# Attention stage in row strips, two heads per PSUM bank, channel sum as a tree on GpSimd

## The chip, the cores and the metric

The kernel runs on one core of one Trainium2 chip. The metric is device time in microseconds, the median of runs. Engines are named as the profile does: PE is TensorE (PEld its weight loads), DVE is VectorE, ACT is ScalarE, POOL is GpSimd.

## What is computed

A macaron block over 32 batches of 256 tokens of 128 features: half a feed-forward stage, attention, half a feed-forward stage. The change is in the attention. There are 16 heads of 8 features. For each of 16 "wavelength" channels Q and K of a head are scaled by a cosine, the scores go through a softmax of their own, and the outputs of the channels are summed with weights:

```python
def wl_step(acc, wl):
    cpm, iw = wl
    m = cpm[None, :, None, None]
    Qw = Q * m
    Kw = K * m
    scores = jnp.einsum('bhqd,bhkd->bhqk', Qw, Kw) * SCALE
    scores = scores * jnp.cos(KERR * scores * scores)
    attn = jax.nn.softmax(scores, axis=-1)
    out = jnp.einsum('bhqk,bhkd->bhqd', attn, V)
    return (acc + out * iw, None)
acc, _ = jax.lax.scan(wl_step, acc0, (cos_pm, interference_weights))
combined = acc / WL_CHANNELS
combined = combined.transpose(0, 2, 1, 3).reshape(B, S, E)
return jnp.einsum('bse,ef->bsf', combined, Wo) + bo
```

The factor with KERR is 1 in fp32 for scores within a bound. The kernel works that bound out at run time and takes the fast attention phase where it holds, as it does here. A channel then differs from another only in the scale of one exponential, so the scores of a head are made once and exponentiated 16 times.

## The kernel before

**Stages.** `load_phase` brings in inputs and derives `chan_scale` (the 256 scales) and small constants. `norm_phase` and `ffn_phase` come before and after attention (suffixes a and c); the change does not touch them. `attention_phase` is the long one.

**Tiling.** `BODIES` is 32: 8 quads of 4 batches by 4 groups of 4 heads. A body has `N_CELLS` = 32 cells, a cell being two channels of one head: two exponentials of 128x2048 (four batches by two key halves by 256 queries, `st` to `ex`) on ScalarE (L757), then the weighted sum `pv` on TensorE (L829), eight matmuls in four column groups, one for each batch, into one PSUM bank. Column `HD` of V is 1 and gives the sum of the softmax. VectorE transposes the bank in 32x32 blocks into `turned` (L943); after the 8 cells of a head `post` divides, weighs by the channel's weight and sums over channels (L905 to L915).

**Units.** Everything else of TensorE is cut into units of one PSUM bank, four slots in turn: "k" and "q" project, "v" projects V, "nat" makes scores with queries on partitions, of which VectorE takes the negative maximum of each row into `peak` (L874), "peak" transposes the maxima so that they can be added to Q, "st" makes scores with keys on partitions, which VectorE copies to `st` (L889), "turn" transposes the finished attention and "wo" multiplies it by Wo. A head's scores are one matmul of the whole 128 rows: heads sit in strips of 32 rows, and K is stored four times, each with the rows of other heads masked to zero (`km`, L861).

**Order.** It is written out. `cells(first, last)` says which units stand ahead of each cell's weighted sum: in a body the st units of its last head (cells 0, 1), turn and wo of the body before (2, 3), and for the body after k, q, v (4, 5, 6), sixteen nat units, two a cell (7 to 14), peak (15), st of its first three heads (16 to 19, 24, 25). TensorE and VectorE follow that list in order, VectorE with a transpose after each cell. `PROLOGUE` holds the units of the first body. ScalarE starts the exponentials of cell m when `pv_ready` says that cell m - 2 has been summed, since `ex` holds two cells:

```python
if w % 2 == 0 and not (isinstance(i, int) and i == 0 and j == 0 and w < 4):
    act.wait_ge(pv_ready, m - 1)
```

GpSimd stages inputs for a body and, once, adds the output's bias to x (L734).

## Time and profile before

| | us |
|---|---|
| median of 3 runs | 4153.64 (4153.03 to 4155.62) |
| span of the profiled execution | 4150.9 |
| ScalarE busy | 3914.3 (94%) |
| TensorE busy | 3493.6 (84%) |
| VectorE busy | 2515.6 (61%) |
| GpSimd busy | 175.1 (4%) |
| first start and last start of an exponential | 244.4, 3971.4 |

The span runs from the first to the last instruction of one profiled execution; the times of the runs are separate executions. The page groups instructions by line, engine, operation and tile. Busy time counts time covered by at least one instruction of the group, the mean is that of one, so where instructions overlap the mean is above busy time over number. A matmul in fp32 leaves two records. Lines are those of the kernel printed above.

### The profile page before, as it was taken

What the parts mean: (1) busy time and instruction counts of PE and PEld (TensorE: products, weight loads), DVE (VectorE), ACT (ScalarE), POOL (GpSimd) and SP (SyncE); (2) the same over time, 40 slices, a digit from 0 to 9 for tenths busy, and PEclk for the clock granted to TensorE, in tenths of its full rate; (3) what the DMA queues carried; (4) which work ended last, traced back from release to release, by engine and by line L of the source; (5) the groups of instructions that cost most, each with busy time, mean ns of one, the idle gap of its engine ahead of it and who ended that gap; (6) DMA issues with size and microseconds to landing.
All of it is one profiled execution on the core that took longest, in us unless ns stands there. A gap on an engine that the chain in (4) does not pass through costs nothing. (4 is left out here: it accounts for less than half of the span.)

```text
span 4150.9 us, 66255 instructions
## 1 busy us (share of the span) xinstructions
PE 3493.6 (84%) x23502; PEld 1521.4 (37%) x23502; DVE 2515.6 (61%) x3829; ACT 3914.3 (94%) x2432; POOL 175.1 (4%) x206
## 2 busy tenths in 40 slices
PE   6798888898888888888888888889888888889658
PEld 3353333333333333333333333334333333333124
DVE  4666665566666655566665655566665656566346
ACT  5569999999999999999999999999999999999965
POOL 2420000000000000000000000000000000000012
PEclk9899999999999999999999999999999999999979
DMA  2000000000000000000000000000000000000001
GB/s 57 1 1 1 1 0 0 0 0 0 0 0 0 0 0 0 0 0 0 0 0 0 0 0 0 0 0 0 0 0 0 0 0 0 0 0 0 1 1 41
DMA packets 17051, 10.67 MB, mean 3 GB/s; under 512 B 240, under 2 KB 16624, under 8 KB 17008
## 3 DMA queue, kind: packets, MB, share of 16 engines
q1 hardware_dynamic: 17008, 10.10, 0.9%
q8 instruction: 26, 0.43, 0.0%
q14 instruction: 17, 0.14, 0.0%
HBM read 5.91 MB, written 4.19 MB: 2 GB/s over the span
## 5 line engine op out<-in xcount | busy, mean ns | idle before, releaser
L757 ACT ACTIVATE ex<-st 128x2048 f32<-128x2048 f32 x2048 | 3711.6, 1896 | 53.4 <-DVE st L889 36.1
L829 PE MATMUL att_psum<-ex,v_now 128*32 128x512 f32 x16384 | 1969.9, 598 | 538.4 <-ACT ex L757 538.4
L943 DVE STREAM_TRANSPOSE turned<-att_psum 128x512 f32<-128x512 f32 x1024 | 729.2, 712 | 1222.2 <-PE att_psum L829 1219.2
L829 PEld LDWEIGHTS att_psum<-ex,v_now 128*32 128x32 f32 x16384 | 427.7, 109 | 1690.7 <-ACT ex L757 892.8
L789 PE MATMUL att_psum<-km,qs 128*128 128x256 f32 x2048 | 510.2, 393 | 3.5 <-DVE km L861 3.5
L801 PE MATMUL att_psum<-qs,km 128*128 128x256 f32 x2048 | 508.8, 392 | 1.0 <-DVE qs L879 1.0
L789 PEld LDWEIGHTS att_psum<-km,qs 128*128 128x128 f32 x2048 | 369.7, 190 | 252.1 <-issue 207.9
L801 PEld LDWEIGHTS att_psum<-qs,km 128*128 128x128 f32 x2048 | 368.4, 189 | 250.0 <-issue 182.8
L874 DVE TENSOR_REDUCE peak<-att_psum 128x2 f32<-128x512 f32 x512 | 345.7, 686 | 80.2 <-PE att_psum L789 80.2
L889 DVE COPY st<-att_psum 128x512 f32<-128x512 f32 x512 | 330.2, 675 | 18.7 <-PE att_psum L801 18.7
L911 DVE TENSOR_TENSOR weighed<-turned,gain 128x1024 f32<-128x1024 f32 x128 | 250.4, 1956 | 4.4
L861 DVE TENSOR_SCALAR km<-att_psum,params,gp 128x512 f32<-128x512 f32 x256 | 187.0, 803 | 10.5 <-PE att_psum L778 10.5
L915 DVE TENSOR_REDUCE att<-weighed 128x64 f32<-128x1024 f32 x128 | 156.2, 1220 | 4.4
L726 POOL COPY gp<-groups 128x325 f32 (+1 forms) x31 | 14.2, 460 | 3382.4 <-DVE v_next L870 3382.4
L778 PE MATMUL att_psum<-rows,gp 128*128 128x512 f32 x256 | 129.3, 629 | 5.0 <-DVE rows L853 5.0
L905 DVE RECIPROCAL gain<-turned 128x128 f32<-128x128 f32 x128 | 122.0, 953 | 4.4
L778 PEld LDWEIGHTS att_psum<-rows,gp 128*128 128x128 f32 x256 | 44.4, 193 | 90.1 <-issue 77.3
L940 DVE COPY v_now<-v_next 128x1024 f32<-128x1024 f32 x31 | 21.5, 694 | 89.4 <-PE att_psum L829 89.4
L813 PEld LDWEIGHTS att_psum<-wo_now,att_t 32*128 32x128 f32 x512 | 61.0, 191 | 30.3 <-DVE att_t L893 30.3
L781 PEld LDWEIGHTS att_psum<-gp,rows 128*128 128x128 f32 x512 | 59.6, 191 | 26.5 <-DVE km L861 26.0
L813 PE MATMUL att_psum<-wo_now,att_t 32*128 32x128 f32 x512 | 67.2, 281 | 1.8 <-DVE att_t L893 0.8
L781 PE MATMUL att_psum<-gp,rows 128*128 128x32 f32 x512 | 63.0, 277 | 0.0
(142 smaller groups left out, 1372.3 us busy)
## 6 DMA issues: line engine op xcount, KB each, us to landing
x<-in_x_dram SPq DMA_DIRECT2D x8, 512.0 KB, 7.5
out_dram<-x SPq DMA_DIRECT2D x4, 1024.0 KB, 5.1
groups<-in_groups_dram SPq DMA_DIRECT2D x1, 650.0 KB, 7.0
params<-in_params_dram SPq DMA_DIRECT2D x1, 632.0 KB, 6.5
early<-in_early_dram SPq DMA_DIRECT2D x1, 392.0 KB, 3.4
```

The costliest lines, as they stand in the source:

```text
L757: nc.scalar.activation(ex[:, w % 4].rearrange("p b k q -> p (b k q)"), st[:, j].rearrange("p b q -> p (b q)"), ACT.Exp, scale=scale).then_ ...
L778: ins = nc.tensor.matmul(bank, w, rows[:, k * BANK:(k + 1) * BANK], start=True, stop=True)
L789: ins = nc.tensor.matmul(bank[:, qc * SEQ:(qc + 1) * SEQ], qs[:, b, qc * P:(qc + 1) * P], km[:, j, b, :], start=(qc == 0), stop=(qc == 1), ...
L801: ins = nc.tensor.matmul(bank[:, kc * SEQ:(kc + 1) * SEQ], km[:, j, b, kc * P:(kc + 1) * P], qs[:, b, :], start=(kc == 0), stop=(kc == 1), ...
L813: ins = nc.tensor.matmul(bank[:, t * P:(t + 1) * P], att_t[:, 2 * k + t // 2, (t % 2) * P:(t % 2 + 1) * P], wo_now[:], start=(t == 0), sto ...
L829: ins = nc.tensor.matmul(psum[STRIP * b:STRIP * (b + 1), PV + c % 4, :], v_now[:, b, kc, j, :], ex[:, 2 * (c % 2):2 * (c % 2) + 2, b, kc, ...
L861: ins = nc.vector.tensor_scalar(km[:, j, 2 * k:2 * k + 2, :], bank.rearrange("p (b q) -> p b q", b=2), col(p, "strip_mask", j, 1), gp[:, G ...
L874: ins = nc.vector.tensor_reduce(peak[:, b, :, STRIP * j:STRIP * j + 1], bank.rearrange("p (c q) -> p c q", c=2), AX.X, ALU.max, negate=True)
L889: ins = nc.vector.tensor_copy(st[:, j, b, :], bank)
L911: nc.vector.tensor_tensor(weighed[:].rearrange("p c d w -> p w c d"), turned[:, :, :, 0:HD], gain[:, 1, :, :].rearrange("p w (c o) -> p w ...
L915: nc.vector.tensor_reduce(att[:, :, j * HD:(j + 1) * HD], weighed[:], AX.X, ALU.add).then_inc(post_step, 1)
L943: nc.vector.transpose(turned[:, 2 * pair:2 * pair + 2].rearrange("p w c s -> p (w c s)"), psum[:, PV + c % 4, :]).then_inc(pv_used, 1)
```

## The change

**Layout.** Scores of a head use only its strip of 32 rows of `qs` and `km`; K is evacuated once, with the bias column GKA, into one `km`. A "burst" takes the place of two units and fills two banks: for a pair of heads ("st", "nat") four matmuls that alternate between the pair's strips, each strip with a bank of its own. There are two slots of two banks, and VectorE evacuates 128x1024 at once.

**Two heads per bank.** A cell is still two channels of one head, but cells alternate between the heads of a pair. V of the second head has its 8 columns behind the 9 of the first, so both accumulate into one bank, and VectorE transposes once for two cells. `sum` columns come at 8 and 17.

**Channel sum.** After four transposes VectorE takes the reciprocal of the sums; `fold` on GpSimd weighs, multiplies 64 blocks of 16 in place and adds halves three times (32, 16, 8 blocks), the second half-pair adding onto `att`. VectorE waits for `folded` before it reuses `turned`.

**Order.** `plan_of` replaces `cells`: st of the second pair in cells 0 to 3; k, q, v in 4, 5, 6; turn and wo in 7, 8; nat in 10 to 13 and 17 to 20; peak in 22; st of the first pair in 24 to 27. Transposes come two to three cells after their sums. V of each pair is copied in turn (`stage_v`).

**Rest.** The output's bias is a 33rd row of Wo, against a row of `att_t` that holds 1/4. A passage that computes exponentials on VectorE is there but unused: `OFFLOADED` is empty. `load_phase` computes `chan_bits` for it.

```diff
-            plan[4] += [("k", 0), ("k", 1)]
-            plan[5] += [("q", 0), ("q", 1)]
-            plan[6] += [("v", 0), ("v", 1)]
-            for n in range(16):
-                plan[7 + n // 2] += [("nat", (n // 4, n % 4))]
-        plan[15] += [("peak", 0), ("peak", 1)]
...
+        plan[4].append(("k", 0))
+        plan[5].append(("q", 0))
+        plan[6].append(("v", 0))
+        for n in range(PAIRS * BPQ):
+            plan[(10, 11, 12, 13, 17, 18, 19, 20)[n]].append(("nat", (n // BPQ, n % BPQ)))
+        plan[22].append(("peak", 0))
...
+OFFLOADED = {}
...
-                        for qc in range(2):
-                            ins = nc.tensor.matmul(bank[:, qc * SEQ:(qc + 1) * SEQ], qs[:, b, qc * P:(qc + 1) * P],
-                                                   km[:, j, b, :], start=(qc == 0), stop=(qc == 1), skip_group_check=True)
+                        for qc in range(2):
+                            for jj in range(HPP):
+                                strip = slice((h * HPP + jj) * STRIP, (h * HPP + jj + 1) * STRIP)
+                                ins = nc.tensor.matmul(psum[:, slot + jj, qc * SEQ:(qc + 1) * SEQ],
+                                                       qs[strip, b, qc * P:(qc + 1) * P], km[strip, b, :],
+                                                       start=(qc == 0), stop=(qc == 1), skip_group_check=True)
...
+                            if not (isinstance(i, int) and m < 2):
+                                act.wait_ge(cell_done, m - 1)
...
+                    for kc in range(2):
+                        for b in range(BPQ):
+                            ins = nc.tensor.matmul(psum[STRIP * b:STRIP * (b + 1), PV + (c // HPP) % 4, :],
+                                                   v_now[:, b, kc, h * HPP + jj, :],
+                                                   ex[:, 2 * jj:odd + 1:odd - 2 * jj, b, kc, :],
+                                                   start=(jj == 0 and kc == 0), stop=(jj == 1 and kc == 1))
+                    ins.then_inc(cell_done, 1)
...
+                    for k, n8 in enumerate((32, 16)):
+                        pool.wait_ge(fold_step, n + 2 + k)
+                        nc.gpsimd.tensor_tensor(flat[:, 0:n8, 0:HPP * V1 - 1], flat[:, 0:n8, 0:HPP * V1 - 1],
+                                                flat[:, n8:2 * n8, 0:HPP * V1 - 1], ALU.add).then_inc(fold_step, 1)
...
+                    group = i * WL + g
+                    dve.wait_ge(cell_done, group * HPP + HPP)
+                    if g % 4 == 0 and not zero(group):
+                        dve.wait_ge(folded, i * 4 + g // 4)
```

The first place is TensorE in the loop, from the first nat unit on. L789 is the nat matmul (x4 two units), L829 the weighted sum. Before:

```order
L789 MATMUL att_psum<-km,qs 128x256 x4
L822 ISA
L829 MATMUL att_psum<-ex,v_now 32x512 x8
L772 REGISTER_ALU
L789 MATMUL att_psum<-km,qs 128x256 x2
L772 REGISTER_ALU
L789 MATMUL att_psum<-km,qs 128x256 x2
L822 ISA
L829 MATMUL att_psum<-ex,v_now 32x512 x8
L772 REGISTER_ALU
L789 MATMUL att_psum<-km,qs 128x256 x2
```

In the changed kernel L874 is the nat matmul and L921 the weighted sum, here from cell 9 to cell 12 of the loop:

```order
L921 MATMUL att_psum<-ex,v_now 32x512 x8
L874 MATMUL att_psum<-km,qs 128x256 x4
L909 REGISTER_ALU
L916 REGISTER_ALU
L921 MATMUL att_psum<-ex,v_now 32x512 x8
L849 REGISTER_ALU
L874 MATMUL att_psum<-km,qs 128x256 x4
L909 REGISTER_ALU
L921 MATMUL att_psum<-ex,v_now 32x512 x8
L849 REGISTER_ALU
L874 MATMUL att_psum<-km,qs 128x256 x4
L909 REGISTER_ALU
```

The same four matmuls stand ahead of a sum, in one burst under one wait, and in two runs of four cells instead of one of eight.

The second place is the end of a head's channels in the loop: on VectorE before,

```order
L943 STREAM_TRANSPOSE turned<-att_psum 128x512
L905 RECIPROCAL gain<-turned 128x128
L906 REGISTER_ALU
L907 TENSOR_TENSOR gain<-gain,iw 128x128
L910 REGISTER_ALU
L911 TENSOR_TENSOR weighed<-turned,gain 128x16x64
L914 REGISTER_ALU
L915 TENSOR_REDUCE att<-weighed 128x8x8
```

and now, on VectorE,

```order
L1051 STREAM_TRANSPOSE turned<-att_psum 128x512
L1054 REGISTER_ALU
L1056 RECIPROCAL sums<-turned 128x128
L951 REGISTER_ALU
L974 TENSOR_REDUCE peak<-att_psum 128x2x2
L951 REGISTER_ALU
L974 TENSOR_REDUCE peak<-att_psum 128x2x2
```

with the rest on GpSimd, which had held only the two staging copies there:

```order
L759 ISA
L761 TENSOR_TENSOR gain<-sums,iw 128x128
L764 ISA
L767 TENSOR_TENSOR turned<-turned,gain 128x64x2x8
L770 REGISTER_ALU
L771 TENSOR_TENSOR turned<-turned 128x32x17
L770 REGISTER_ALU
L771 TENSOR_TENSOR turned<-turned 128x16x17
L773 REGISTER_ALU
L777 REGISTER_ALU
L779 TENSOR_TENSOR att<-turned 128x8x16
```

The weighing and the sum over channels have left VectorE; on GpSimd each step stands behind the one before, and the next staging copies stand behind a fold.

The third place is TensorE's prologue. Before:

```order
L778 MATMUL att_psum<-rows,gp 128x512 x4
L781 MATMUL att_psum<-gp,rows 128x32 x8
L789 MATMUL att_psum<-km,qs 128x256 x32
L794 MATMUL att_psum<-params,peak 128x128 x8
L801 MATMUL att_psum<-qs,km 128x256 x28
L829 MATMUL att_psum<-ex,v_now 32x512 x8
L801 MATMUL att_psum<-qs,km 128x256 x4
```

L860, L864, L874, L880 and L889 are the same kinds of work now:

```order
L860 MATMUL att_psum<-rows,gp 128x512 x4
L864 MATMUL att_psum<-gp,rows 128x32 x8
L874 MATMUL att_psum<-km,qs 128x256 x32
L880 MATMUL att_psum<-params,peak 128x128 x8
L889 MATMUL att_psum<-qs,km 128x256 x20
L921 MATMUL att_psum<-ex,v_now 32x512 x8
L889 MATMUL att_psum<-qs,km 128x256 x4
L921 MATMUL att_psum<-ex,v_now 32x512 x8
```

Of the st matmuls, 28 stood ahead of the first weighted sum and 20 do now.

## Rows read from the trace of the kernel before

**Rows 1.** The page, part 1: busy us (share of the span) and instructions of each engine.

```profile
PE 3493.6 (84%) x23502; PEld 1521.4 (37%) x23502; DVE 2515.6 (61%) x3829; ACT 3914.3 (94%) x2432; POOL 175.1 (4%) x206
```

**Rows 2.** L757 in whole and four windows: duration min/median/max, first and last start.

```profile
L757 ACT ACTIVATE ex<-st x2048: 1888/1893/1916, 244.4 to 3971.4; 128x2048 f32<-128x2048 f32 x187
...
L757 ACT ACTIVATE ex<-st x65: 1888/1894/1913, 478.0 to 594.5; 128x2048 f32<-128x2048 f32 x65
...
L757 ACT ACTIVATE ex<-st x65: 1889/1892/1897, 3856.2 to 3971.4; 128x2048 f32<-128x2048 f32 x65
...
L757 ACT ACTIVATE ex<-st x19: 1892/1893/1894, 478.0 to 510.4; 128x2048 f32<-128x2048 f32 x19
...
L757 ACT ACTIVATE ex<-st x16: 1892/1904/1913, 510.4 to 538.7; 128x2048 f32<-128x2048 f32 x16
```

**Rows 3.** Timeline of TensorE in cells 31, 0, 7 and 8: start, us, instruction, idle before.

```profile
476.33 1.92 PE L829 MATMUL att_psum<-ex,v_now 128*32 128x512 f32 x16 [1.68 <-ACT ex L757]
479.93 1.92 PE L829 MATMUL att_psum<-ex,v_now 128*32 128x512 f32 x16 [1.68 <-ACT ex L757]
...
509.82 1.92 PE L829 MATMUL att_psum<-ex,v_now 128*32 128x512 f32 x16
511.67 1.99 PE L789 MATMUL att_psum<-km,qs 128*128 128x256 f32 x8
513.60 1.92 PE L829 MATMUL att_psum<-ex,v_now 128*32 128x512 f32 x16
```

**Rows 4.** The page, part 5: busy us and mean ns of one, idle before.

```profile
L829 PE MATMUL att_psum<-ex,v_now 128*32 128x512 f32 x16384 | 1969.9, 598 | 538.4 <-ACT ex L757 538.4
...
L801 PE MATMUL att_psum<-qs,km 128*128 128x256 f32 x2048 | 508.8, 392 | 1.0 <-DVE qs L879 1.0
...
L801 PEld LDWEIGHTS att_psum<-qs,km 128*128 128x128 f32 x2048 | 368.4, 189 | 250.0 <-issue 182.8
```

**Rows 5.** Timeline of all engines from the start of attention to its first sums.

```profile
209.49 6.27 PE L778 MATMUL att_psum<-rows,gp 128*128 128x512 f32 x8 [5.02 <-DVE rows L853]
...
220.93 11.42 PE L789 MATMUL att_psum<-km,qs 128*128 128x256 f32 x44 [3.46 <-DVE km L861]
...
222.45 0.69 DVE L874 TENSOR_REDUCE peak<-att_psum 128x2 f32<-128x512 f32 x1 [1.26 <-PE att_psum L789]
...
236.71 0.69 DVE L874 TENSOR_REDUCE peak<-att_psum 128x2 f32<-128x512 f32 x1 [0.17 <-PE att_psum L789]
...
240.79 0.69 DVE L889 COPY st<-att_psum 128x512 f32<-128x512 f32 x1 [1.29 <-PE att_psum L801]
...
244.44 7.31 ACT L757 ACTIVATE ex<-st 128x2048 f32<-128x2048 f32 x4 [36.13 <-DVE st L889]
...
254.23 1.91 ACT L757 ACTIVATE ex<-st 128x2048 f32<-128x2048 f32 x1 [2.48 <-PE att_psum L829]
```

**Rows 6.** Busy time, granted clock, DMA share and GB/s in one stretch.

```profile
3900.00:3920.00 20.00, 10.26 (x88) 2.37 (x92) 5.49 (x9) 20.00 (x12) 0.00 (x0) 1.00 0.00 0
```

**Rows 7.** Timeline of VectorE after the last exponential.

```profile
3975.34 0.72 DVE L943 STREAM_TRANSPOSE turned<-att_psum 128x512 f32<-128x512 f32 x1 [2.88 <-PE att_psum L829]
3976.09 0.95 DVE L905 RECIPROCAL gain<-turned 128x128 f32<-128x128 f32 x1
...
3979.33 1.22 DVE L915 TENSOR_REDUCE att<-weighed 128x64 f32<-128x1024 f32 x1
...
3987.16 0.69 DVE L899 TENSOR_TENSOR x<-x,att_psum 128x512 f32<-128x512 f32 x1 [1.02 <-PE att_psum L813]
```

**Rows 8.** Groups of GpSimd, shapes apart: busy us, mean ns, idle before.

```profile
L256 POOL TENSOR_SCALAR ln_normed_a_next<-x,ln_rstd_a_next,ln_shift_a_next 128x128 f32<-128x128 f32 x40 | 29.4, 750 | 25.1 <-DVE ln_shift_a_next L232 25.1
...
L256 POOL TENSOR_SCALAR normed_a<-x,ln_rstd_a,ln_shift_a 128x128 f32<-128x128 f32 x40 | 17.8, 457 | 25.1 <-DVE ln_shift_a L232 25.1
...
L734 POOL TENSOR_TENSOR x<-x,params 128x8192 f32<-128x8192 f32 x1 | 17.5, 17489 | 0.0
```

**Rows 9.** Timeline of VectorE after the load stage.

```profile
17.50 1.64 DVE L215 BATCH_NORM_STATS2 ln_stats_a<-x 128x6 f32<-128x128 f32 x8 [7.86 <-PEq L74]
```

More of the change, by code:

```diff
@@ L620, in _ @@
                 sp.wait_ge(stored, 16 * 4)
-N_CELLS = HPG * WL // 2
 BODIES = QUADS * GROUPS
-def cells(first, last):
-    plan = [[] for _ in range(N_CELLS)]
-    plan[0] += [("st", (3, 0)), ("st", (3, 1))]
-    plan[1] += [("st", (3, 2)), ("st", (3, 3))]
+PAIRS, HPP = 2, 2
+PAIR_CELLS = HPP * WL // 2
+CELLS = PAIRS * PAIR_CELLS
+V1 = HD + 1
+OFFLOADED = {}
+PASSES = 7
+ACT_PAIR = 2 * PAIR_CELLS - len(OFFLOADED)
+SLOTS = 4 + (1 if OFFLOADED else 0)
+EXP_TOP = 64 * 2 ** 23
+MANTISSA, ONE_BITS, EXPONENT = 0x007FFFFF, 0x3F800000, 0x7F800000
@@ new lines, in plan_of, with place @@
+        plan[22].append(("peak", 0))
+        for b in range(BPQ):
+            plan[24 + b].append(("st", (0, b)))
+    return plan
+PROLOGUE = ([("k", 0), ("q", 0), ("v", 0)] + [("nat", (n // BPQ, n % BPQ)) for n in range(PAIRS * BPQ)] +
+            [("peak", 0)] + [("st", (0, b)) for b in range(BPQ)])
+BURSTS_FIRST = sum(len(c) for c in plan_of(True, False))
+BURSTS = sum(len(c) for c in plan_of(False, False))
+assert len(PROLOGUE) % 2 == 0 and BURSTS_FIRST % 2 == 0 and BURSTS % 2 == 0
+def place(kind, k, first, last):
+    return [x for c in plan_of(first, last) for x in c].index((kind, k))
@@ new lines, in _, with body @@
+                stage(1, PROLOGUE.index(("v", 0)) + 1)
+                def body(i, first, last):
+                    if not first:
+                        fold(i - 1, 3, False)
+                    if first:
+                        stage(2, bursts_before(0) + place("v", 0, True, False) + 1)
+                    for half in range(3):
+                        fold(i, half, first, last)
+                body(0, True, False)
+                with pool.Fori(1, BODIES - 2) as i:
+                    fold(i - 1, 3, False)
+                    stage(i + 2, bursts_before(i) + (place("v", 0, False, False) + 1))
+                    for half in range(3):
+                        fold(i, half, False)
@@ L848, in _ @@
+                for u, kind in enumerate(("turn", "wo")):
+                    burst(kind, 0, n0 + u, 2 * (u % 2), BODIES, False, False)
         @block.vector
```

455 lines of the change are left out of this document (267 added, 188 removed).

## Prediction

> **What bounds the kernel now.** The page gives ScalarE as the busiest engine, 3914 of 4150.9 us [rows 1], nearly all of it in one line, the 2048 exponentials of 128x2048 of L757. Busy and idle time don't say whether they could run closer together, because one exponential of 1.89 us overlaps the next: a wait shorter than the overlap shows as no idle time. So I read starts. The stage runs from the first start at 244.4 us to the last at 3971.4 [rows 2] plus 1.89: 3728.9 us. In one full body of the loop (64 exponentials) 65 starts span 478.0 to 594.5 us, 1.820 us each. In the last body, which projects nothing for a next one, 65 starts span 3856.2 to 3971.4, 1.800 each. Within the full body the first 19 starts (478.0 to 510.4) are 1.800 apart, and the next 16 (510.4 to 538.7) 1.887 [rows 2]. ScalarE alone therefore needs 1.800, and something adds 1.3 us to each full body.
>
> TensorE's rows say what. A cell is two exponentials, 3.60 us. With nothing else queued, two weighted sums (L829) start at 476.33 and 479.93, 3.60 apart, waiting for ScalarE. With two units of scores between them they start at 509.82 and 513.60, 3.78 apart, without a wait, and the score units start 1.85 us after the sum [rows 3]. So a weighted sum takes 1.85 us of TensorE and two score units 1.93, and such a cell is 0.18 us too long for ScalarE. The kernel puts wo, the units of k, q and v, and then sixteen nat units into cells 3 to 14 in a row. TensorE falls behind, and `act.wait_ge(pv_ready, m - 1)` makes the exponentials follow. It may be late by a margin first: the sum of 509.82 could have begun at 478.0 + 1.8 + 8 x 3.60 = 508.6 plus 0.1 for handing on, so it is 1.1 us late, and the starts stretch from the next cell on. I take **1.06 us** as the margin.
>
> **Term 1, the exponentials.** Their number, size and line stay, two to a cell, with the same wait. What changes is what lies between the weighted sums. A burst makes scores of two heads in two row strips, as many matmul records as two units before. Bursts stand in cells 0 to 3, 10 to 13, 17 to 20 and 24 to 27. Even if a burst costs the old 1.93 us, four cells make TensorE late by 4 x 0.18 = 0.7 us, below 1.06, and each empty cell gives back 1.75. Only cells 0 to 6, where k, q and v follow, reach 7 x 0.18 = 1.25 us, 0.2 over the margin. If two strips run side by side, a burst is half of 1.93 plus what the change of form costs: I take 1.1 us, and nothing is late. That parts of the array overlap is in the rows: L829, in four column groups, has records of 598 ns, of which 1969.9/16384 = 120 ns are busy time of their own, a fifth; L801, one matrix at a time, has 392 ns against 248 [rows 4]. Row strips are not in this trace; I go by the nearest row, L829, and keep 1.93 us as the other end. So all 2048 run at 1.800: 2047 x 1.800 + 1.89 = 3686.5 us, **42.4 us less**. Of that 31 x 1.3 = 40 is the queue above; 2.5 is the wait at 254.23 us [rows 5], where TensorE had score units of three more heads to finish ahead of its first sum; these leave the prologue. It is the spreading that earns the 42; the strips make it safe.
>
> The clock could spoil this, as TensorE gets more idle. But in 3900 to 3920 us, with only weighted sums and 10.26 of 20 us busy, the granted clock is 1.00, the level of 2.4 GHz [rows 6]. I charge nothing.
>
> **Term 2, the start.** From TensorE's first work at 209.49 us to the first exponential at 244.44 [rows 5] lies the prologue. Before, the projections run in 6.27 us, K is evacuated in eight masked copies, and scores begin at 220.93; the 16 nat units have their maxima from 222.45 to 236.71 + 0.69. After, K is evacuated once, and scores can begin when v is done, near 217.9. A VectorE pass of 128x1024 takes 1.22 us [rows 7] and between the maxima lie 0.17 us, so a burst costs VectorE 1.39; from the first at 219.1 eight end near 230.2. From the last maximum to the first copy (237.40 to 240.79) it was 3.4; with an addition twice as wide 3.9. Four copies add 3 x 1.39 + 1.22: the first exponential comes near **239.7, 4.7 us earlier**. If TensorE does not overlap strips, each of twelve bursts is 1.93 instead of 1.39, 6.5 more, and this is a loss of 2. GpSimd's new memsets are of one row and four of 128x8, and lie before v's evacuation.
>
> **Term 3, the end.** After the last transpose VectorE divides (3976.09), weighs and sums; attention is ready at 3979.33 + 1.22 = 3980.55 [rows 7]. After, the reciprocal stays, until 3977.04, and GpSimd folds: products of 128 and 1024 elements, sums of 544, 272, 128 and 128, 2224 in all. Its addition of 8192 took 17.49 us, 2.13 ns an element [rows 8], so they cost 4.7 us; an operation of 128 elements takes 0.457 us where 0.27 would follow, so 0.2 to 0.4 us of fixed cost for each of six: 7.1 us as the high side, and 0.4 for handing on. Attention is ready near 3984.5, 4.0 us later. The last transposes and Wo go in one burst each instead of two halves that overlapped evacuation; two passes of 128x1024 on the path cost 1.3 us more. **5.3 us later** in all; 2.5 is the other end.
>
> The Trainium skill, GPSIMD Engine Reference (Performance versus the Vector engine), has an addition of 2048 fp32 elements at 4497 ns on GpSimd and 2293 on VectorE, and keeps elementwise work on VectorE. The 2.13 ns an element above agrees; by its figures the fold would be an estimated 4.9 us and this term 3.1.
>
> **The fold inside the loop: nothing, up to 13 us.** `turned` is reused, so VectorE waits for `folded` before the first transpose of each quarter, and behind that wait stand the evacuations of later bursts, for which TensorE waits. The tightest place is the fourth fold. In cell 2 the sum (1.9 us), a burst (1.1), its copy (1.2), the transpose (0.7) and the reciprocal (1.0) bring VectorE to 6 us after the cell's start; TensorE wants its turn burst 20 us after it, with q still to be evacuated. That leaves 13 us; 7.1 fits. VectorE can slow GpSimd: the same 128x128 operation took 457 ns in one stage and 750 in another [rows 8], a factor 1.64, and 11.6 still fits. Four folds take 28 to 46 of a body's 115 us. VectorE gets lighter (half the transposes, one copy of K, no weighing).
>
> **Edits at nothing.** The output's bias was one operation on GpSimd beside the prologue; it becomes a 33rd row of Wo in matmuls of the same columns. The product chan_bits adds one small VectorE operation to the load stage, before 7.86 us of VectorE's idle time [rows 9]. No DMA is added.
>
> **Sum.** -42.4 - 4.7 + 5.3 = -41.8 us. The profiled span is 4150.9 us, 2.7 below the median 4153.64. So 4109.1 profiled and **4112 us** as a median.
>
> **Rivals.**
> *Strips don't overlap, their weight loads stay hidden.* 0.2 us a body is 6 us, and the start loses 6.5: 4124. For it: no row has strips. Against: L829.
> *Slower: strips serialize with their loads.* If a load of 0.19 us [rows 4] waits for the matmul of the other strip, a burst is 8 x (0.19 + 1.93/8) = 3.4 us, and each of its 16 cells 1.65 us too long. Less the margin at each of four groups that is 22.6 us a body; with 24 us in the prologue 4112 + 31 x 22.6 + 24 = 4840. It decides from a burst of 2.06 us, where 16 x 0.31 + 0.5 for k, q, v less four margins give the old 1.3 us back: only 0.13 above the old units.
> *Slower: the fold.* Each us above 13 costs 31 us; a fold of 16 us, over twice my sum, gives 4112 + 93 = 4205.
> *No change.* Other waits, or GpSimd's new traffic, stretch ScalarE by the same 1%: 4150. Against: no row shows ScalarE slowed but by a wait.
>
> The Trainium skill, TensorE: Matmul & The Clock Gate (Part 3, packing small matmuls), says that matmuls in different row strips run at once, four of them measured 3.07 times as fast. By it a burst is the short one, the main case. No row here can show it; the overlap of L829's column groups speaks for it.
>
> **Chances.** Forecast: 0.74. Strips not overlapping, 4124: 0.12. Serialized loads: 0.04. Fold above 13 us: 0.03. No change: 0.04. Below 4101: 0.03. The predicted time is the first. Its own range is 4105 to 4119 (start, end and the clock's phase in the feed-forward stages by 3 each way); to hold 8 in 10 it takes in the second case with its spread: 4101 to 4130. A measurement can tell about 0.2%, 8 us, from no change. Faster 0.89, same 0.04, slower 0.07.
>
> **What the changed profile would show.** Term 1: 65 starts of a full body span 115.2 us, and L921's sums stay 3.60 apart in cells with a burst. Overlap: the busy time of the score matmuls is near 130 ns a record instead of 250. Term 2: first exponential near 239.7. Term 3: from the last exponential's end to the last addition into x 19.8 us instead of 14.6. Fold: 6 to 8 us from the reciprocal, and no wait of VectorE for GpSimd with TensorE behind it. The prediction is wrong if exponentials stretch in cells 10 to 13 or 17 to 20, or wait for TensorE in cells 7 to 9.

## The result, and the profile after

The changed kernel takes **4114.25 us** (median of 4 runs, 4111.5 to 4117.07) against 4153.44 (4 runs) for the kernel before: a ratio of 0.9906, with a 95% interval of 0.9892 to 0.9921. The forecast was 4112 with a range of 4101 to 4130, and its main case's own range, 4105 to 4119, holds the result too. The profiled span is 4111.7 us, 39.2 less than the 4150.9 of before.

The page of the changed kernel, part 1 (busy us, share, instructions), answers to [rows 1]. ScalarE is still the bound, with as much work. VectorE has lost 986 us, TensorE 396, and GpSimd has 662 more.

```profile
PE 3098.0 (75%) x23502; PEld 1144.0 (28%) x23502; DVE 1529.6 (37%) x2102; ACT 3889.5 (95%) x2432; POOL 836.7 (20%) x913
```

The exponentials of the changed kernel (L838), in whole and for one full body, as in [rows 2] (count, duration min/median/max, first and last start). The second line holds one start ahead of the body, which ends with the start at 589.7: 65 intervals from 472.7, 1.800 us each, where the body of before had 1.820.

```profile
L838 ACT ACTIVATE ex<-st x2048: 1887/1892/1913, 241.6 to 3928.7; 128x2048 f32<-128x2048 f32 x187
...
L838 ACT ACTIVATE ex<-st x66: 1887/1892/1901, 472.7 to 589.7; 128x2048 f32<-128x2048 f32 x66
```

TensorE's timeline of the changed kernel answers to [rows 3]: start, us, instruction, idle time before it and what ended it. Between two sums stands a burst of one block's scores for two heads. The sums' starts are 3.78, 3.42 and 3.68 apart, 3.63 on average (3.60 over a longer stretch), and TensorE waits for ScalarE ahead of each. Before, two units in a cell took 1.93 us and nobody waited.

```profile
474.62 1.92 PE L921 MATMUL att_psum<-ex,v_now 128*32 128x512 f32 x16 [1.60 <-ACT ex L838]
476.48 1.13 PE L889 MATMUL att_psum<-qs,km 32*128 32x256 f32 x8
478.40 1.92 PE L921 MATMUL att_psum<-ex,v_now 128*32 128x512 f32 x16 [0.79 <-ACT ex L838]
480.25 1.13 PE L889 MATMUL att_psum<-qs,km 32*128 32x256 f32 x8
481.82 1.92 PE L921 MATMUL att_psum<-ex,v_now 128*32 128x512 f32 x16 [0.44 <-ACT ex L838]
...
485.50 1.92 PE L921 MATMUL att_psum<-ex,v_now 128*32 128x512 f32 x16 [0.69 <-ACT ex L838]
```

The page's part 5 (busy us and mean ns of one, then idle time before) answers to [rows 4]. The sums cost what they did and wait longer for ScalarE (894.1 us instead of 538.4). The score matmuls have records of 406 ns but only 294.0/2048 = 144 ns of busy time each, where L801 had 248: the two strips run side by side.

```profile
L921 PE MATMUL att_psum<-ex,v_now 128*32 128x512 f32 x16384 | 1973.1, 599 | 894.1 <-ACT ex L838 894.1
...
L889 PE MATMUL att_psum<-qs,km 32*128 32x256 f32 x2048 | 294.0, 406 | 1.4 <-DVE qs L979 1.4
```

The timeline of the end answers to [rows 7]. The fold is the stretch on GpSimd (POOL) from 3934.37 to 3940.2 us, 5.8 us, and the last addition into x ends at 3948.58, 18.0 us after the last exponential (14.6 before).

```profile
3934.37 0.40 POOL L761 TENSOR_TENSOR gain<-sums,iw 128x128 f32<-128x128 f32 x1 [23.42 <-DVE sums L1056]
3934.86 2.01 POOL L767 TENSOR_TENSOR turned<-turned,gain 128x1024 f32<-128x1024 f32 x1
3936.94 2.21 POOL L771 TENSOR_TENSOR turned<-turned 128x544 f32<-128x544 f32 x2
3939.23 0.47 POOL L781 TENSOR_TENSOR turned<-turned 128x128 f32<-128x128 f32 x1
3939.77 0.44 POOL L784 TENSOR_TENSOR att<-att,turned 128x128 f32<-128x128 f32 x1
3940.36 1.87 PE L895 MATMUL att_psum<-params,att 128*32 128x128 f32 x8 [7.84 <-POOL att L784]
...
3947.36 1.22 DVE L995 TENSOR_TENSOR x<-x,att_psum 128x1024 f32<-128x1024 f32 x1 [3.89 <-PE att_psum L901]
```

Where the 39.2 us went, by differences of the two traces:

| stretch | before | after | difference | forecast |
|---|---|---|---|---|
| span's start to first exponential | 244.44 | 241.64 | -2.80 | -4.7 |
| first exponential to the last one's end | 3728.87 | 3688.90 | -39.97 | -42.4 |
| from there to the last addition's end | 14.55 | 18.03 | +3.48 | +5.3 |
| the rest | | | +0.07 | 0 |
| sum | | | -39.2 | -41.8 |

The first row flatters the change. Of its 2.80 us, 1.4 lie ahead of attention: its first matmul starts at 208.05 us instead of 209.49. In the runs below whose code is the same up to there it starts anywhere from 208.1 to 211.6 us, so this is a difference between executions. From that matmul to the first exponential it is 33.59 us instead of 34.94, a gain of 1.35 where 4.7 were forecast. The second row falls short by 2.4.

The timeline of the changed kernel shows a reason that the prediction doesn't have. The same sixteen matmuls of a weighted sum take 3.64 and 3.48 us in the first two cells and 1.92 from the third on:

```profile
245.41 3.64 PE L921 MATMUL att_psum<-ex,v_now 128*32 128x512 f32 x16 [3.71 <-ACT ex L838]
...
250.99 3.48 PE L921 MATMUL att_psum<-ex,v_now 128*32 128x512 f32 x16
...
255.46 1.92 PE L921 MATMUL att_psum<-ex,v_now 128*32 128x512 f32 x16
```

And the table of windows (length, TensorE's busy time and records, granted clock, DMA share, GB/s) has the clock fall to 0.50, the level of 1.2 GHz, behind the first nat bursts and rise at the end of the second sum:

```profile
218.00:221.00 3.00, 2.61 (x18) 0.84 0.00 0
221.00:224.00 3.00, 3.00 (x16) 0.50 0.00 0
...
251.00:254.00 3.00, 3.00 (x18) 0.50 0.00 0
254.00:257.00 3.00, 3.00 (x28) 0.97 0.00 0
```

In the kernel before, the same count of nat matmuls, over all 128 rows, runs from 220.93 us without a pause too. There the clock is low for 3.4 us and back at 1.00 among them:

```profile
221.00:224.00 3.00, 3.00 (x9) 0.59 0.00 0
...
227.00:230.00 3.00, 3.00 (x15) 1.00 0.00 0
```

### The profile page after: what moved, and what is told of

It is laid out like the page before. It is cut to its first block and busy times, and to the rows that moved or that the text cites. A ratio compares the mean times of both kernels' runs of the same rounds, so it can differ in the third digit from the quotient of the medians.

```text
span 4111.7 us, 63163 instructions
## 1 busy us (share of the span) xinstructions
PE 3098.0 (75%) x23502; PEld 1144.0 (28%) x23502; DVE 1529.6 (37%) x2102; ACT 3889.5 (95%) x2432; POOL 836.7 (20%) x913
## 5 line engine op out<-in xcount | busy, mean ns | idle before, releaser
L838 ACT ACTIVATE ex<-st 128x2048 f32<-128x2048 f32 x2048 | 3686.7, 1893 | 36.9 <-DVE st L986 34.7
L921 PE MATMUL att_psum<-ex,v_now 128*32 128x512 f32 x16384 | 1973.1, 599 | 894.1 <-ACT ex L838 894.1
L921 PEld LDWEIGHTS att_psum<-ex,v_now 128*32 128x32 f32 x16384 | 433.1, 109 | 2079.2 <-issue 1140.0
L986 DVE COPY st<-att_psum 128x1024 f32<-128x1024 f32 x256 | 313.5, 1225 | 853.2 <-PE att_psum L889 853.2
L974 DVE TENSOR_REDUCE peak<-att_psum 128x4 f32<-128x1024 f32 x256 | 313.8, 1226 | 799.5 <-PE att_psum L874 799.4
L1051 DVE STREAM_TRANSPOSE turned<-att_psum 128x512 f32<-128x512 f32 x512 | 359.3, 707 | 214.9 <-POOL att L779 111.9
L889 PE MATMUL att_psum<-qs,km 32*128 32x256 f32 x2048 | 294.0, 406 | 1.4 <-DVE qs L979 1.4
L874 PE MATMUL att_psum<-km,qs 32*128 32x256 f32 x2048 | 292.5, 404 | 0.5 <-DVE peak L974 0.5
L771 POOL TENSOR_TENSOR turned<-turned 128x544 f32<-128x544 f32 (+1 forms) x256 | 276.6, 1081 | 20.1
L767 POOL TENSOR_TENSOR turned<-turned,gain 128x1024 f32<-128x1024 f32 x128 | 259.6, 2028 | 10.0
L889 PEld LDWEIGHTS att_psum<-qs,km 32*128 32x128 f32 x2048 | 178.1, 187 | 227.8 <-issue 211.1
L874 PEld LDWEIGHTS att_psum<-km,qs 32*128 32x128 f32 x2048 | 177.0, 186 | 223.6 <-issue 207.9
L860 PE MATMUL att_psum<-rows,gp 128*128 128x512 f32 x256 | 129.2, 629 | 5.0 <-DVE rows L947 5.0
L1056 DVE RECIPROCAL sums<-turned 128x128 f32<-128x128 f32 x128 | 122.1, 954 | 4.4
L860 PEld LDWEIGHTS att_psum<-rows,gp 128*128 128x128 f32 x256 | 44.4, 193 | 90.0 <-issue 57.9
```

The costliest lines, as they stand in the source:

```text
L767: nc.gpsimd.tensor_tensor(both, both, gain[:].rearrange("p w c (j o) -> p (w c) j o", o=1) .to_broadcast([P, 64, HPP, HD]), ALU.mult).then ...
L771: nc.gpsimd.tensor_tensor(flat[:, 0:n8, 0:HPP * V1 - 1], flat[:, 0:n8, 0:HPP * V1 - 1], flat[:, n8:2 * n8, 0:HPP * V1 - 1], ALU.add).then_ ...
L838: nc.scalar.activation(ex[:, 2 * jj + k].rearrange("p b k q -> p (b k q)"), st[:, h, jj].rearrange("p b q -> p (b q)"), ACT.Exp, scale=sca ...
L860: ins = nc.tensor.matmul(psum[:, slot + t, :], w, rows[:, t * BANK:(t + 1) * BANK], start=True, stop=True)
L874: ins = nc.tensor.matmul(psum[:, slot + jj, qc * SEQ:(qc + 1) * SEQ], qs[strip, b, qc * P:(qc + 1) * P], km[strip, b, :], start=(qc == 0), ...
L889: ins = nc.tensor.matmul(psum[:, slot + jj, kc * SEQ:(kc + 1) * SEQ], km[strip, b, kc * P:(kc + 1) * P], qs[strip, b, :], start=(kc == 0), ...
```

## Experiments

Three questions were open: which part of the change earns the 40 us in the loop, how near the fold is to its limit, and whether the low clock in the prologue is what the prologue and the first body lack. A fourth came up on the way: ScalarE is now the only bound, and VectorE is 63% idle, so can VectorE take exponentials over? "Body" below is the mean distance between the first exponentials of two following bodies, worked out from their starts, without the first body; a body of 64 exponentials without a wait is 115.20 us.

**1. Spreading alone, in the kernel before.** Strips, fold and everything else stay as they were; the nat units go into cells 7 to 17, one and two in turn, instead of two each in cells 7 to 14.

```
-            plan[7 + n // 2] += [("nat", (n // 4, n % 4))]
-        plan[15] += [("peak", 0), ("peak", 1)]
+            plan[7 + (2 * n + 2) // 3] += [("nat", (n // 4, n % 4))]
+        plan[18] += [("peak", 0), ("peak", 1)]
...
-            plan[16 + b // 2] += [("st", (0, b))]
-            plan[18 + b // 2] += [("st", (1, b))]
+            plan[19 + b // 2] += [("st", (0, b))]
+            plan[21 + b // 2] += [("st", (1, b))]
```

> The kernel before, with nothing but the list of cells changed: the sixteen nat units go into cells 7 to 17, one and two in turn, instead of two each in cells 7 to 14; peak goes to cell 18, st of the first two heads to 19 to 22. Whole-array scores, masked K, post on VectorE all stay. Theory Q (the exponentials stretched because TensorE fell behind in an unbroken run of cells 0.18 us too long): the stretch of 1.29 us in 31 bodies and of about 1.1 in the first is gone, 41 us less, 4112 us; 65 starts of a full body span 115.2 us. Rival S (the row strips and their shorter bursts are what freed ScalarE): no change, 4153.

Measured: 4114.86 us, ratio 0.9907 (0.9891 to 0.9924), body 115.21. Four changed lines of the old kernel's plan give all that the rebuilt stage gives. A cell with one unit, 1.07 us from its start to that of the next sum where nothing waits, lets TensorE catch up between two cells of two, as the margin of the prediction wants:

```profile
506.62 1.13 PE L789 MATMUL att_psum<-km,qs 128*128 128x256 f32 x4
508.17 1.92 PE L829 MATMUL att_psum<-ex,v_now 128*32 128x512 f32 x16 [0.42 <-ACT ex L757]
510.02 1.99 PE L789 MATMUL att_psum<-km,qs 128*128 128x256 f32 x8
511.95 1.92 PE L829 MATMUL att_psum<-ex,v_now 128*32 128x512 f32 x16
```

**2. Strips without the spreading**, and **3. strips written one after the other.** In the second, the loop over the two heads stands outside the one over the halves, at both places that make scores.

```
-            plan[(10, 11, 12, 13, 17, 18, 19, 20)[n]].append(("nat", (n // BPQ, n % BPQ)))
+            plan[(9, 10, 11, 12, 13, 14, 15, 16)[n]].append(("nat", (n // BPQ, n % BPQ)))
```

> The changed kernel with its eight nat bursts in cells 9 to 16 in a row instead of in two runs of four. Theory Q, with a burst of 1.13 us as the changed kernel's trace shows: such a cell takes TensorE 3.0 of 3.60 us, nothing is late however long the run, 4114 us. Rival P (only the new places of the bursts matter, strips or not): eight cells in a row bring the old 1.3 us a body back, 4154.

> The changed kernel with the four matmuls of a score burst ordered head by head (both of the first strip, then both of the second) instead of alternating. If matmuls of different strips overlap only where they stand next to each other, a burst lies between 1.13 and 1.93 us. Theory Q: even at 1.93 us only cells 0 to 6 go 0.2 us over the margin, so 0 to 6 us in the loop and 0 to 6 in the prologue, 4114 to 4126. Rival (a strip's next weight load waits for its own matmul): a burst of over 2.06 us, and exponentials stretch in every run of four: at 2.5 us 0.75 x 16 - 4 x 1.06 + 0.5 = 8.3 us a body, 4370.

Measured: 4114.49 us (0.9902, 0.9886 to 0.9919) and 4113.35 us (0.9903, 0.9886 to 0.9919), bodies of 115.20 us both, the records of a burst over 1.13 and 1.14 us, which is 1.07 from the burst's start to that of a sum behind it. With 1.85 us for the sum and 1.07 for the burst a cell has 0.7 us to spare, so eight of them in a row do no harm: in the loop spreading and strips each suffice alone. The order of the code doesn't matter for the overlap either.

**4 and 5. One strip for both heads**, spread as in the change and bunched as in 2. The second head's scores are made from the first head's strip, so its attention is not the reference's; all else is done.

```
-                                strip = slice((h * HPP + jj) * STRIP, (h * HPP + jj + 1) * STRIP)
+                                strip = slice(h * HPP * STRIP, (h * HPP + 1) * STRIP)
```

> The changed kernel with both heads' scores of a burst taken from the first head's strip, so that no two matmuls of a burst lie in different strips; the number, size and banks of the matmuls stay, and the second head's attention is wrong. Theory (a burst takes 1.14 us because the two strips work at once): the burst takes TensorE 1.93 us like two units of the kernel before, eight records of 0.21 us one after another. In the loop only cells 0 to 6 go over the margin, 0.2 us in 31 bodies, and the prologue's twelve bursts cost a few us: 4120 to 4126. Rival (a matmul of 32 rows is short by itself): the burst stays 1.14 us and the time 4114.

> The same with the eight nat bursts in cells 9 to 16 in a row (the output wrong as before). Theory Q: with bursts of 1.93 us the run is too long again. TensorE enters cell 9 at its margin of 1.06 us (0 to 6, then wo in cell 8), so eight cells stretch by 0.18 each, 1.4 us, and 0.2 before: 1.6 x 31 = 50 us and the prologue's 6, 4165 to 4175, the kernel before's time or more. Rival (a burst is short by itself): 4114, like the bunched kernel with strips.

Measured: 4145.36 us (0.9979, 0.9970 to 0.9989), body 115.35; bunched 4168.15 us (1.0035, 1.0021 to 1.0049), body 116.20. The eight score matmuls of a burst now have records over 1.99 us, and the loop does what the queue says: hardly anything is lost when spread (0.15 us a body, 0.2 expected), 1.0 when bunched (1.6 expected). The first time is 20 us above its expectation all the same, and the loss lies ahead of the loop. From the first matmul of attention to the first exponential it is 50.41 us instead of 33.59 (+16.8), the first body takes 127.65 (+10.0), and the others give 30 x 0.15 = 4.6: 31.4 in all, and the medians differ by 31.1. The bunched run has the same prologue and first body (+16.8, +10.3), so its time lies within its expectation, 4165 to 4175, by luck: the loop cost 30 us instead of 50, what lies ahead of it 27 instead of 6. The timeline of the spread one-strip kernel shows why. The eight nat bursts run in a piece without a wait, and yet take 2.8 us each, not the 1.93 of the loop:

```profile
219.43 22.17 PE L874 MATMUL att_psum<-km,qs 32*128 32x256 f32 x64
```

The windows of this kernel (columns as above) show the clock fall while these matmuls run without a pause, and it doesn't rise again among them:

```profile
218.00:221.00 3.00, 3.00 (x21) 1.00 0.01 3
221.00:224.00 3.00, 3.00 (x14) 0.92 0.00 0
224.00:227.00 3.00, 3.00 (x8) 0.50 0.00 0
```

It stays at 0.50 until 291.8 us, through the first four sums, and is 1.00 from there to the end of the exponentials.

**6 and 7. A longer fold.** One useless addition on GpSimd within each fold, behind its first product, of 2048 and then 6144 elements. Shown is the longer one.

```
+                    nc.gpsimd.tensor_tensor(waste[:], s.ft[:, 0:6144], s.ft[:, 0:6144], ALU.add)
                     flat = turned[:].rearrange("p w c s -> p (w c) s")
```

> The changed kernel with one addition of 2048 elements of no use between the two products of every fold on GpSimd: 6.1 us become about 10.5. Theory (a fold is free up to 13 us): 4114 plus 4.4 us at the end of attention, 4119. Rival (VectorE's wait for the fold already passes on to TensorE): 4.4 us in each body, 4255.

> The same with 6144 elements: folds of about 19.2 us, 78 of a body's 115 us for GpSimd. Theory (free up to 13 us, each further us costs one in every body): 6.2 x 31 = 192 us and 13 at the end, 4319; by the changed kernel's own rows (reciprocal done 5.9 us into cell 2, turn burst 20.4 us into it, q evacuated 2.0 us after the fold, margin 1.3) 5.5 x 31 + 13, 4298. Rival (VectorE has room, the wait is absorbed): 4127.

Measured: 4118.23 us (0.9918, 0.9902 to 0.9935), body 115.20, where the addition takes 3.60 us: only the fold at the end shows. The longer one, 10.43 us, gives 4253.93 us (1.0243, 1.0226 to 1.0260), body 119.47: 30 bodies of 4.27 more, 0.9 in the last one and 10.4 at the end are 139.5, and the medians differ by 139.7. The timeline of that kernel has the place that the prediction names, the fourth fold, with the queue behind it: VectorE's transpose waits for the fold, q's evacuation stands behind the transpose, TensorE's turn burst waits for it, and ScalarE for TensorE's sums.

```profile
495.90 10.43 POOL L764 TENSOR_TENSOR waste<-ft 128x6144 f32<-128x6144 f32 x1
...
511.80 0.72 DVE L1051 STREAM_TRANSPOSE turned<-att_psum 128x512 f32<-128x512 f32 x1 [9.97 <-POOL att L784]
...
513.82 1.88 PE L895 MATMUL att_psum<-params,att 128*32 128x128 f32 x8 [3.94 <-DVE qs L962]
...
518.61 5.72 ACT L838 ACTIVATE ex<-st 128x2048 f32<-128x2048 f32 x3 [4.00 <-PE att_psum L921]
```

The fold is 10.43 + 5.84 = 16.3 us here and costs 4.27 a body, so its limit is 12.0 us if each us above it costs one, near the 13 of the prediction. The expectations of 4319 and 4298 were too high mainly because the addition was charged at 2.13 ns an element and takes 1.70.

**8. More work for TensorE in the prologue.**

```
                 for n, (kind, k) in enumerate(PROLOGUE):
                     burst(kind, k, n, 2 * (n % 2), -1, False, False)
+                    if n >= 3:
+                        nc.tensor.matmul(psum[:, 7, :], col(p, "ident"), s.ft[:, 0:BANK], start=True, stop=True)
```

> The changed kernel with one useless 128x128x512 matmul put behind each prologue burst on TensorE, from the first nat burst on, into a bank that nobody reads. In the changed kernel the last nat bursts of the prologue came 1.71 us apart, the first exponential at 241.6 us, and the first body took 117.6 us instead of 115.2, all with TensorE at half speed. Theory (it is the low clock that costs these us, and TensorE gets its full speed if it is given more to do): nat bursts under 1.5 us apart, first exponential 2 to 3 us earlier, first body 115.2 to 116 us, total 4 to 6 us less than the changed kernel's 4114, so 4108 to 4110. Rival (the clock doesn't rise for this): each useless matmul lengthens TensorE's queue by about 0.4 us at half speed, 12 of them 5 us, and the total becomes about 4119.

Measured: 4119.36 us (0.9918, 0.9904 to 0.9931). The theory is right on the clock, up to the first exponential, and wrong on the time. The rival's 4119 came true by luck, as it had the clock stay low. The granted clock is 1.00 from 215 to 245 us, and a nat burst takes 1.06 us where bursts came 1.71 apart:

```profile
222.33 1.13 PE L874 MATMUL att_psum<-km,qs 32*128 32x256 f32 x8
223.39 1.13 PE L930 MATMUL att_psum<-ft,params 128*128 128x512 f32 x2
224.45 1.13 PE L874 MATMUL att_psum<-km,qs 32*128 32x256 f32 x8
...
248.72 3.64 PE L921 MATMUL att_psum<-ex,v_now 128*32 128x512 f32 x16 [3.28 <-ACT ex L838]
```

But the useless matmul takes 1.06 us too, 0.41 more than the clock gives back, and the first exponential comes at 244.96 us, 3.3 later (3.25 from attention's first matmul). TensorE then waits 3.28 us for it, is back at half speed from 247.4 us on (3.64 for the sum), and the first body is as long as in the changed kernel, 117.70.

**9 to 11. Exponentials on VectorE.** The kernel has the code for it (seven passes a unit, one in each cell, in the order of VectorE's queue); the table says for which cells of a head pair, and where the passes begin. The three runs:

```
-OFFLOADED = {}
+OFFLOADED = {7: 0, 15: 8}
...
+OFFLOADED = {15: 2}
...
+OFFLOADED = {9: 0, 15: 7}
```

> The changed kernel with its unused passage in use: of the 32 exponentials of a pair of heads those of cells 7 and 15 (the second of each) are computed on VectorE in seven passes of 2048 elements. ScalarE has 60 instead of 64 in a body, 108.0 us, 230 us less in all: 3884. VectorE has about 42 us of its own in a body and 4 x (3 x 1.2 + 4 x 2.3) = 51 more, 93 of 108, so it keeps up. Rival: GpSimd and VectorE slow each other as in the row where a GpSimd operation took 750 instead of 457 ns; with the passes 1.64 times as long VectorE needs 126 us a body and the kernel is slower than both, near 4460.

> The changed kernel with 2 of each body's 64 exponentials moved to VectorE, with 5 cells of lead (the run with 4 of 64 had them finish only at or after the cell that needed them, and lost 130 us). Theory A (that run lost because the passes came later than their cells; with half the passes and more lead they are in time): each body is 2 x 1.80 = 3.60 us shorter, 32 bodies 115 us, total about 4000. Theory B (VectorE's passes stand in order before its folds, statistics and copies, and slow GpSimd's adds beside them, so TensorE still waits for it at some cell of each body): bodies of 115 to 121 us, total 4110 to 4300.

> As the run with 2 of 64 exponentials on VectorE, but the two cells are spread over the body (one started at cell 0 for cell 9, one at cell 7 for cell 15). Theory A (what hurts is that passes finish too late; the spread gives each the most room): total about 4000. Theory B (VectorE's passes at cells 7 to 15 stand between the turned statistics and the end of the sums, where TensorE waits for VectorE): slower than the run with the two close together, by 1 us or more per body, 30 us or more in all.

The last expectation counts wrongly: the table holds for both head pairs, so that run moves 4 of 64, and its theory A would have meant 3884 us.

Measured: 4242.3 us (1.0211, 1.0194 to 1.0228), 4135.39 (0.9954, 0.9939 to 0.9969) and 4131.68 (0.9946, 0.9931 to 0.9962), each slower than the changed kernel. Run 9 meets neither of its two times, run 10 its theory B. Run 11 meets neither of its own: it is not slower than run 10 (bodies of 116.05 and 116.04). From the starts of the exponentials, the waits above 1.80 us by place (mean of 28 bodies; cells 0 to 15 are the first pair, 16 to 31 the second):

| moved | body | without waits | waits ahead of cells |
|---|---|---|---|
| 7, 15, 23, 31 | 119.43 | 108.0 | 8 to 10: 4.59; 16, 17: 1.94; 24, 25: 3.92; 0: 0.87 |
| 15, 31 | 116.04 | 111.6 | 2: 0.48; 10: 1.82; 16, 18: 1.19; 0: 0.87 |
| 9, 15, 25, 31 | 116.05 | 108.0 | 10: 5.46; 16: 0.82; 26: 0.81; 0: 0.87 |

Two things stand out. Each exponential left out costs some 0.8 us at the next cell: ScalarE runs one exponential ahead, and the buffer that it wants is not yet read. And in runs 10 and 11 the largest wait is that of cell 10. Run 9 waits 3.92 us in the second pair too; over the kernel its TensorE waits 309 us for the last of the seven passes, L1041. The timeline of run 11 around cell 10 of the first pair:

```profile
604.42 3.74 DVE L1029 SCALAR_TENSOR_TENSOR ex<-frac 128x2048 f32<-128x2048 f32 x1
...
606.09 6.13 POOL L771 TENSOR_TENSOR turned<-turned 128x544 f32<-128x544 f32 x2
...
617.40 0.48 DVE L969 TENSOR_TENSOR v_next<-att_psum,gp 128x128 f32<-128x128 f32 x2
617.80 2.28 DVE L1041 SCALAR_TENSOR_TENSOR ex<-ex,bits 128x2048 f32<-128x2048 f32 x1
...
618.10 2.29 POOL L752 COPY gp<-groups 128x326 f32 x1 [4.73 <-DVE v_next L969]
...
620.00 0.71 DVE L1051 STREAM_TRANSPOSE turned<-att_psum 128x512 f32<-128x512 f32 x1
...
621.37 1.21 DVE L989 COPY att_t<-att_psum 32x1024 f32<-32x1024 f32 x1
...
622.63 2.05 PE L901 MATMUL att_psum<-wo_now,att_t 33*128 33x128 f32 x16 [2.68 <-DVE att_t L989]
...
628.20 1.91 ACT L838 ACTIVATE ex<-st 128x2048 f32<-128x2048 f32 x1 [4.83 <-PE att_psum L921]
```

The turn burst is ready at 617.8, but its copy (L989) stands on VectorE behind a pass and a transpose; TensorE waits 2.68 us ahead of Wo's matmuls, with the sums of two cells behind them. Cells 4 to 8 of the first pair carry k, q, v, turn and wo; the second pair carries none of these, and in this run its cells show only the 0.8 behind each exponential left out.

**12. Exponentials moved in the second pair alone, and smaller useless matmuls.** The table of moved cells becomes one for each pair, with the counts of the waits to match.

```
-OFFLOADED = {}
+OFFLOADED = ({}, {9: 0, 15: 7})
...
+                    if n >= 3:
+                        nc.tensor.matmul(psum[:, 7, 0:P], col(p, "ident"), s.ft[:, 0:P], start=True, stop=True)
...
+                        for _ in range(3 if first and c == 0 else 0):
+                            nc.tensor.matmul(psum[:, 7, :], col(p, "ident"), s.ft[:, 0:BANK], start=True, stop=True)
```

> The changed kernel with two separate edits that the trace can tell apart. Edit 1: of each body's 64 exponentials 2 go to VectorE, both in the second head pair (its cells 9 and 15, passes begun at its cells 0 and 7, as in the run where both pairs had them); the first pair keeps all its exponentials on ScalarE. In that run the second pair's cells waited 0.81 us behind each exponential left out and nowhere else (ScalarE runs one exponential ahead and its buffer is not free), while the first pair's cell 10 waited 5.5 us for VectorE. Theory: a body is 115.20 - 2 x 1.80 + 2 x 0.82 = 113.24 us, 32 bodies 63 us less. Rival: the first pair's late cells were only the place where VectorE's whole load of a body showed, and the waits move to the second pair: bodies of 115.2 us or more, total 4115 or more. Edit 2: the useless matmuls behind the prologue bursts are 128 columns wide instead of 512 (a quarter of the 1.06 us that each took), and three of 512 columns stand ahead of the first cell's sums, where TensorE was idle for 3.7 us. Theory: nat bursts 1.3 to 1.4 us apart instead of 1.71, first exponential near 239 us instead of 241.6, and no waits of 0.6 and 1.8 us in the first body's cells 1 and 2; 4 to 5 us less. Rival (so few columns don't bring the full clock): first exponential at 243 us or later. Together about 4047 us by the two theories.

Measured: **4053.08 us** (5 runs, 4050.27 to 4054.61), ratio 0.9759 (0.9745 to 0.9772): 61 us faster than the changed kernel. The body is 113.32 us where 113.24 was expected, and the waits that are left are two a body:

```profile
ACT ex L838 <- PE att_psum L921: 46.9, 64, 0.8
```

(us in total, times, the longest.) Of edit 2 a part came true. The nat bursts follow each other in 1.48 us instead of 1.71, but in the st bursts, from 232.5 us, the clock is low again, and the first exponential comes at 241.72 us, where it was (33.04 us behind attention's first matmul instead of 33.59). The matmuls ahead of the first sums did their part: the sum takes 1.92 us at 247.21 instead of 3.64, and the first body is 0.4 us above the others, where it was 2.4. Together this is 2.6 us of the 4 to 5 expected of edit 2.

```profile
231.06 1.13 PE L889 MATMUL att_psum<-qs,km 32*128 32x256 f32 x8 [1.18 <-DVE qs L983]
...
235.27 2.08 PE L889 MATMUL att_psum<-qs,km 32*128 32x256 f32 x8
...
242.74 4.54 PE L939 MATMUL att_psum<-ft,params 128*128 128x512 f32 x6
247.21 1.92 PE L921 MATMUL att_psum<-ex,v_now 128*32 128x512 f32 x16
```

## Why the prediction was right

The main term was right in mechanism and size. That 4112 lies only 2 us from 4114.25 is in part luck: term 1 fell short by 2.4 us and term 2, measured within attention, by 3.3, and term 3 gave 1.8 of this back. In the profiled spans another 1.4 us came from ahead of attention.

**What bounds the kernel** was read rightly, from starts instead of busy time. The full body went from 116.49 to 115.20 us, the last body's pace; 30 x 1.29 and 1.2 in the first body are the 40. Run 1 isolates the cause in the old code.

**"It is the spreading that earns the 42; the strips make it safe"** is half of it. Spreading is enough (run 1), but so are the strips (run 2); only with neither (run 5) does the body come back to 116.2. The margin is borne out: bursts of 1.93 us cost 0.15 us a body in groups of four (0.2 foreseen), nearly all of it ahead of cell 8. In a group of eight they cost 1.0 (run 5) and not the 1.6 expected. That figure had TensorE enter the group as late as the margin allows; it entered some 0.6 us less late, an estimate from the two.

**The burst**, 1.1 us by the overlap of the column groups of L829, is 1.07. Taking the nearest row and keeping 1.93 as the other end was sound.

**Term 1** was 2.4 us too large, and the failing step is "2.5 is the wait at 254.23 us ... these leave the prologue". In the kernel before the clock was 1.00 there, and the wait was queue. TensorE has less queued ahead of its first sums now, but works it off at half speed, so the first body still loses 2.44 us. Run 12 got 2.0 of them back with three matmuls ahead of the first sum, which then ran at full clock; that settles the cause.

**Term 2** was mis-sized: -4.7 against -2.80, of which 1.4 lie ahead of attention and not in the change, so it is 1.35 in the prologue. The scores began 0.5 us earlier than forecast, counted from attention's first matmul. Two steps failed. The first is the burst paced by VectorE, 1.39 us. While the clock was 1.00 the first three maxima followed each other without a pause (3.69 us from 217.11 us); at 0.50 the bursts came 1.71 apart, with VectorE idle for 0.48 us between its passes. The prediction asked for the clock in the loop alone [rows 6], and not in the prologue, where it mattered. The second is the 3.9 us from the last maximum to the first copy. It took 5.6, from 229.33 us to 234.93, with the transposes of the maxima at half speed:

```profile
229.47 1.94 PE L880 MATMUL att_psum<-params,peak 128*128 128x128 f32 x8 [1.42 <-DVE peak L974]
...
234.93 1.23 DVE L986 COPY st<-att_psum 128x1024 f32<-128x1024 f32 x1 [2.26 <-PE att_psum L889]
```

That the clock is the cause is shown by run 8: at full clock a burst is 1.06 us, and from the last maximum to the first copy it is 3.8. The gain itself could not be had so; run 12 shows that the cheaper matmuls don't keep the clock up to the end.

**Term 3** was +5.3 against +3.48. The fold takes 5.8 us instead of 7.1: the operations of 1024, 544 and 272 elements take 2028, 1383 and 778 ns, 2.0 to 2.9 ns an element with all that is fixed, and those of 128 take 0.40 to 0.47 us. With 0.2 us of fixed cost for each of the six on top of 2.13 ns the sum is 5.9, so 0.4, the end that the prediction took, was too much. Handing on took 0.1 us instead of 0.4, and what follows the fold cost 1.1 us more than before instead of 1.3. The Trainium skill's figures (GPSIMD Engine Reference, Performance versus the Vector engine) gave an estimated 4.9 us for the fold and 3.1 for the term; the trace lies between them and the high side, nearer to the page.

**The fold in the loop** costs nothing. VectorE does wait for it, 111.9 us in 32 waits at L779 and 23.8 in 33 at L784, and no exponential waits for that: the bodies are 115.20 us. The limit of 13 us is 12.0 (run 7), the place is the one named. That VectorE makes it 1.64 times as long did not show, as the operations took as long in the loop as at the end. It is a matter of VectorE's work beside it: in run 9 the addition of 544 elements took 3259 ns instead of 1383.

**The rivals.** "Strips don't overlap, 4124" was tried in run 4: 4145. Its loop was right and its prologue was not. The prologue and the first body cost 26.8 us instead of the 6.5 foreseen, and by the rows of run 4 the half clock is what makes them some 20 us dearer (an estimate: no run has one strip at full clock there). The time would have fallen outside the range given. "Serialized loads, 4840" is ruled out by the bursts of 1.13 us, and by run 3 for the other order.

## What to carry to other kernels

Read the pace of a bound engine from the starts of its instructions, not from its idle time, and compare a stretch with and without the other work; here 1% hid in overlaps of 0.09 us. If one engine feeds another in fixed cells, first spread the extra work so that no run of full cells is longer than the margin: four lines of a plan gave what a rebuilt stage gave. An idle engine can take work from the bound one only in cells where nobody waits for its queue: two exponentials a body, one from each head pair, cost 21 us (run 10), and two from the second pair gained some 60 (run 12).

## What the runs showed of the hardware

- **TensorE's clock fell under unbroken work** (run 4): 64 score matmuls of 32x128 by 32x256 ran from 219.43 us without a pause; near 224 us the granted clock went from 1.00 to 0.50, and eight bursts took 22.17 us, 2.8 each. It rose at 291.8 us, in the first body. In the kernel before, 64 records of 128x128 by 128x256 in the same place, without a pause too, had it back at 1.00 from 225 us on. With a 128x128 by 128x512 matmul behind each burst of the two-strip kernel it stayed at 1.00 (run 8), with 128 columns until 232 us (run 12). Here the small matmuls paid with the clock where they ran alone; in the loop, between weighted sums, the same bursts ran at full speed. Which property of the matmuls it goes by no run shows.
- **Matmuls of two row strips start together**: in run 3, where one strip's matmuls stand ahead of the other's in the code, the eight records of a burst still start in four pairs, 13 ns apart (7 where they alternate), and the burst is as short. In run 4, with one strip, there are no pairs: the records start 0.22 us apart. A record does not name its strip, so that a pair is one matmul of each strip is read from this. It is 1.07 us against 1.93 in one strip, 1.8 times as fast.
- **VectorE and GpSimd slow each other**: in run 9 GpSimd's addition of 544 elements went from 1383 to 3259 ns and its copy of 128x326 from 458 to 2293 ns, when VectorE ran passes of 128x2048 with two inputs beside them, and the pass of L1029 took 3.74 us (median) instead of the 2.25 of run 10. In run 11 the same pass took 3.74 us in the 62 cases with the fold's product and addition beside it and 2.28 in the 65 with nothing on GpSimd. One input is enough to slow GpSimd: in run 10 the addition of 544 elements took 2.3 us where it ran beside L1018 and L1022, passes of one input. The Trainium skill, GPSIMD Engine Reference (Specifications), says that GpSimd's interfaces to SBUF are shared with VectorE, with contention when VectorE's instruction has two SBUF inputs or is in a 2-port performance mode. The rows with two inputs agree; in which mode L1018 and L1022 ran no row shows.
